# Three bursts of codebook products in each group at unequal distances on TensorE

## The diff under test

Within each of the four groups the second slot moves from index 14 to 8 of its step and the third from 22 to 10. In products counted from the first slot of a group, the slots stood at 0, 32 and 64 and the next group's first at 96; now they stand at 0, 26 and 52, and the next at 96. Nothing is added or left out, and the order of the slots is the same.

```diff
         for g in range(4):
-            together([(16 + 4 * g, 6), (17 + 4 * g, 14), (18 + 4 * g, 22)],
+            together([(16 + 4 * g, 6), (17 + 4 * g, 8), (18 + 4 * g, 10)],
                      [chain_t(2 * g), chain_t(2 * g + 1), chain_t_(2 * g), chain_t_(2 * g + 1)])
```

## What the kernel has to compute

```python
x = x + matmul(fake_quant(layernorm(x)), fake_quant(ctx))      # 2 x (1024x2048)(2048x2048)
h = layernorm(x)
dots = h @ expand(centroids, codebooks).T                      # 32 clusters
dots = layernorm(dots) * ln_weight                             # mean and variance, eps 1e-5
m = softmax(dots) > 0.5                                        # masks of tokens and of clusters
W = expand(codes, codebooks)                                   # (2048, 2048)
y = (h @ W.T + bias) * (any(m, -1)[:, None] & repeat(any(m, 0), 64)[None, :])
out = x + y
```

## The kernel as it stood

| | |
|---|---|
| median of three runs | 979.59 us |
| profiled execution | 982.69 us |
| its span | 980.9 us |
| TensorE matmul busy | 917.5 us, 94% |
| VectorE busy | 657.4 us, 67% |
| ScalarE busy | 336.1 us, 34% |
| DMA queue's share of 16 engines | 64.4% |
| chain that ended last: TensorE / DMA / VectorE | 71% / 11% / 10% |
| the chain's share on line 1270 (steps), on line 1241 (slots) | 56%, 4% |

### Its profile

How to read it: one execution, slowest core, us unless ns; L and a number is a source line. 1 busy time by engine, 2 the same in 40 slices (tenths; PEclk the granted TensorE clock), 3 DMA queues, 4 the chain that set the end, 5 groups by cost and what they waited for, 6 DMA issues and landing times.

```text
span 980.9 us, 13305 instructions
## 1 busy us (share of the span) xinstructions
PE 917.5 (94%) x5011; PEld 423.5 (43%) x5011; DVE 657.4 (67%) x1038; ACT 336.1 (34%) x416; POOL 54.4 (6%) x158
## 2 busy tenths in 40 slices
PE   0668999999999999999999999999999999999998
PEld 0213555444444454444444444444444444444443
DVE  5788877788767437387888656656648476584733
ACT  2883454486545322223232233331123121221200
POOL 0021110121111010000000000000000000000000
PEclk9989999999999999999999999999999999999999
DMA  7997987836998967588775675253644536445232
GB/s 227 412 343 280 312 311 266 304 137 212 295 276 256 275 237 230 176 241 226 207 208 188 193 250 171 87 182 107 205 151 139 172 89 204 145 157 178 86 109 74
DMA packets 97403, 203.95 MB, mean 208 GB/s; under 512 B 37280, under 2 KB 38560, under 8 KB 92960
## 3 DMA queue, kind: packets, MB, share of 16 engines
q1 hardware_dynamic: 97344, 203.15, 64.4%
HBM read 136.99 MB, written 58.79 MB: 200 GB/s over the span
## 4 chain that ended last, share of the span: by engine, by line
PE 71%; DMA 11%; DVE 10%; issue 4%; ACT 2%; SPq 1%; POOL 1%; DVEq 0%; ACTq 0%; POOLq 0%
PE ps L1270 56%; PE ps L1101 9%; DMA r_ctx<-in_ctx 7%; PE ps L1241 4%; DVE r_big L1321 3%; DVE r_mid L1331 1%; DMA r_mid<-in_ctx 1%; ACT r_q1T L877 1%; DVE r_mid L1343 1%; DMA r_x<-in_L_ffn_codebooks 1%; DVE r_q1T L1549 1%; DVE r_big L1561 1%; DVE stats L1334 1%; DMA r_x<-in_x 1%; DMA r_ctx<-x2T_spill 0%
## 5 line engine op out<-in xcount | busy, mean ns | idle before, releaser
L1101 PE MATMUL ps<-r_big,r_q1T 128*128 128x512 f16 x1024 | 240.6, 390 | 5.9 <-DVE r_mid L1331 2.5
L1270 PE MATMUL ps<-r_big,r_ctx 128*128 128x512 f16 x768 | 169.4, 379 | 0.0
L1101 PEld LDWEIGHTS ps<-r_big,r_q1T 128*128 128x128 f16 x1024 | 99.4, 100 | 127.7 <-issue 16.1
L1270 PEld LDWEIGHTS ps<-r_big,r_ctx 128*128 128x128 f16 x768 | 73.5, 98 | 94.2 <-issue 8.2
L1270 PE MATMUL ps<-r_big,r_x 128*128 128x512 f16 x480 | 104.9, 379 | 0.8 <-issue 0.8
L1270 PE MATMUL ps<-r_big 128*128 128x512 f16 x480 | 104.9, 379 | 0.0
L1270 PE MATMUL ps<-w,r_ctx 128*128 128x512 f16 x384 | 84.5, 379 | 0.2 <-DMA r_ctx<-x2T_spill 0.2
L1021 ACT ACTIVATE r_q1T<-ps 128x512 f32<-128x512 f32 x32 | 18.9, 592 | 170.2 <-PE ps L1270 170.2
L1270 PEld LDWEIGHTS ps<-r_big,r_x 128*128 128x128 f16 x480 | 46.8, 98 | 57.7 <-ACT ps L1004 1.2
L1270 PEld LDWEIGHTS ps<-r_big 128*128 128x128 f16 x480 | 47.0, 98 | 56.6
L1028 ACT ACTIVATE r_big<-ps 128x512 f16<-128x512 f32 x72 | 37.6, 600 | 77.1 <-PE ps L1241 77.1
(11 more groups left out here) (167 smaller groups left out, 1089.6 us busy)
## 6 DMA issues: line engine op xcount, KB each, us to landing
r_ctx<-in_ctx SPq DMA_DIRECT2D x24, 1024.0 KB, 9.0
r_ctx<-x2T_spill SPq DMA_DIRECT2D x48, 512.0 KB, 4.4
x_spill<-r_mid SPq DMA_DIRECT2D x32, 512.0 KB, 4.6
r_x<-in_x SPq DMA_DIRECT2D x28, 512.0 KB, 5.5
x2T_spill<-r_mid SPq DMA_DIRECT2D x12, 1024.0 KB, 6.2
r_ctx<-x_spill SPq DMA_DIRECT2D x48, 256.0 KB, 3.9
out<-r_ctx SPq DMA_DIRECT2D x48, 256.0 KB, 3.7
r_mid<-codes_u SPq DMA_DIRECT2D x34, 256.0 KB, 5.4
```

What stands on the lines that cost most here:

```text
L1101: return pe.matmul(ps[:, n, :], lhs[:, k, :, e], q2[:, k, e, n * NB:(n + 1) * NB], start=(k == 0 and e == 0), stop=(k == KP - 1 and e == 1))
L1270: mm = pe.matmul(ps[:, bank(n), :], x[k][:, v, :], w[:, k, u, :], start=(name == "P4" and k == 0 and i == 0), stop=(k == 7 and i == 2), sk ...
```

## On the chip

Change in run time: -0.43%.

The kernel after takes 975.3 us (median of 18 runs, 972.21 to 978.16) against 979.82 us of the kernel before, measured again in 18 runs (976.82 to 981.93). The ratio is 0.9957 with a 95% interval of 0.9948 to 0.9967: 0.43% faster, 4.2 us (3.2 to 5.1).

The account below looks back on a forecast made before the run. The prediction took TensorE as the limit in steps 16 to 31 and behind them, and subtracted its waits for VectorE: 979.59 - 2.6 = 977.0 us, with a range of 976.0 to 979.2 us.

Parts of the forecast that it names:

- all three waits go and none comes: TensorE's three waits for VectorE at the fourth link of groups' first slots, 2.6 us in all, vanish; no new ones appear.
- the opposing case: Shortened intervals are too tight, each of the eight costing 0.89 us: 984.1 us; chance of over 0.2% slower 0.06.
- the long distance: Interval behind a group's third slot: grows by 12 products to 11.5 us, covering 10.4 us work and about 0.7 us start.
- the short distances are long enough: Shortened intervals fall to 7.5 us against VectorE's 5.1 us of work; tightest, third group's first slot, has 8.0 us but starts early.
- the saving reaches the end: TensorE also sets the time behind steps 16 to 31, so the 2.6 us saving should reach the kernel's end.
- The saving of 2.6 us: TensorE's three waits for VectorE from 440 to 650 us, 2.6 us in all, taken off the kernel's time.

## Review

### Why the direction was right and the size too small

**Main cause, shown.** Between the products of steps 16 to 31 stand bursts (slots) of sixteen matmuls in groups of three; behind each burst VectorE drains its outputs and forms the operands of the next. From the end of a group's third burst to the end of the next group's first VectorE sets a period of 9.93 us, because it forms operands with two comparisons there. At equal distances the matmuls need only 8.86 us, so TensorE lost 1.07 us at each of three places. A distance of 44 products gives 11.45 us, and the loss is gone: from the first burst of step 16 to step 48 it took 207.60 us before and 204.26 us after. Moving only the third slot, which makes that distance 44, took 204.38 us; moving only the second, which leaves it at 32, took 208.08 us; leaving out the second comparison with no slot moved took 204.31 us.

**That all three waits go and none comes: right.** No idle time for VectorE's drains is left on TensorE, and none of the eight shortened distances took the 0.89 us that the opposing case set for each. The forecast asked the long distance to cover 10.4 us of work and a start 0.7 us late, 11.1 us in all; 9.93 us is what it has to cover, as only the fourth link needs the last drain, and 11.45 us is above both.

**That the short distances are long enough: right, and for the reason given.** In the tightest place, behind the third group's first burst, VectorE reads two outputs before it drains; the forecast was 8.0 us of work, and it took 8.1 us (485.78 to 493.87) and was done 1.25 us before the fourth link of the second burst, which needs it, at 495.12. That link came 1.32 us behind the burst's first (493.80), where the forecast had 1.4 us. That it begins early enough there is the doing of the long distance: with the second slot moved alone the same place cost TensorE a new wait of 0.26 us by the profile.

**That the saving reaches the end: right.** From step 48 to the end of the span both kernels took 336.6 us.

**The saving of 2.6 us, taken as the sum of idle times: the step that failed.** The forecast took what TensorE loses from the idle times that the profile puts before its matmuls. The time from the first burst of step 16 to step 48 became 3.34 us shorter, of which 3 x 1.07 = 3.21 us are the three places and 0.13 us a shorter wait at step 48 (0.78 to 0.65 us), which lies within what the six profiles scatter there (0.65 to 0.80 us). So the term of 2.6 us should have been 3.2 us. The idle time in a row counts from the end of the matmul before, and a row of 0.38 us overlaps the next when matmuls follow each other at 0.216 us (the ends of matmuls are modelled in the profile). A gap thus costs its 0.88 us and the lost overlap of 0.38 - 0.216 = 0.16 us, 1.04 of the 1.07 us measured. With the slots placed so that the distance behind a third one was 36 products, the overlap alone took the loss, 0.2 us at each place, and the profile showed no wait for VectorE at all. The right reading of the kernel before was the distance between starts: 9.93 us where 8.86 us are needed, which would have given 979.6 - 3.2 = 976.4 us.

The Trainium skill bears on this in "TensorE: Matmul & The Clock Gate". Its section on single matmul latency gives (398 + N) / 2.4 ns for one matmul at the full clock, by estimate 379 ns for N = 512. Its section "Step-by-step: what each phase is for" gives 512/2.4 + 2.5 ns, about 216 ns, from one matmul to the next. The traces agree with both: rows of 379 ns (median), and 0.2156 us a product between starts, at a granted clock of 1.00. The Trainium skill's "Perfetto Trace Analysis", on identifying the most-contended engine, says that the matmul busy share is no good measure of how near TensorE is to its peak, because matmuls are pipelined; here the idle time between them misled as well (0.88 us by the row, 1.07 us lost).

**The range, too narrow below.** Even with 3.3 us the forecast is 976.5 us from the median of 979.82 us, and 975.3 us was measured. The three kernels whose time from step 16 to step 48 is 204.3 to 204.4 us (the change, the third slot moved alone, one comparison left out) took 975.3, 975.8 and 976.15 us, and the runs of the kernel after alone spread over 6 us, so a lower end of 976.0 us left no room for this. The first burst of step 16 started at 436.73 us in the kernel before, at 433.07 us in the kernel after, and at 434.27, 436.02 and 436.03 us in three kernels with other places of the slots; the five differ only behind that point. Most of this stands already at the first product of step 0, at 340.8 us before and 336.7 us after, while from step 48 to the end all six profiles took 336.6 us.

One part of that spread is TensorE's clock: from 320 to 340 us the granted clock averaged 0.91 in the kernel before (part of the time at 1.2 GHz, the rest at 2.4), after TensorE had stood idle for 1.87 us, and 1.00 in the kernel after, where that idle time was 1.09 us; by estimate this cost 0.09 x 20 = 1.8 us in that one execution. The 3.3 us lie within the timed interval of 3.2 to 5.1 us. What the other 0.9 us of the ratio are was not settled: no trace shows anything of the change outside the stretch, and chance in the part ahead of step 0 is the likely reason, but that is argued and not shown: there is one profile of each kernel.

### What to carry to other kernels

Where bursts of work alternate on a busy engine and a helper (a second engine that prepares their operands and takes their outputs) serves them, place them by the helper's work in each interval and not at equal distances; the sum over a group may be ample while one interval is too short, and a short interval may lean on slack left by the long one. Read the cost of a wait on TensorE from the distance between starts with and without it, as the idle time in the row leaves out the lost overlap, and a small wait may not show at all.

### What was not expected of the hardware

Three waits of 0.88 us by the profile cost 1.07 us each, and three of 0.2 us were invisible: in the latter the fourth link started 0.18 us late, hardly more than the 0.16 us by which the rows of two matmuls overlap, and no idle time was left in the rows. VectorE's period of 9.93 us from a third burst to the next was the same within 0.01 us in three kernels with their slots at different places (9.93, 9.94 and 9.94 us), while the whole runs of one kernel spread by 6 us.
